# Self attention: four transposes of a step issued alternately with three value matmuls

## What was changed

In a step that has both, the four transposes and the three value matmuls are issued alternately: transpose, value, transpose, value, transpose, value, transpose. The waits that stood ahead of the transposes and of the values stand ahead of the first of each. `t` is signalled by the fourth transpose as before, `pv` by the third value matmul.

```diff
+            def turn_block(k, t):
+                return pe.transpose(bank[2 + k % 2][:, t * P:(t + 1) * P],
+                                    pr[:, k // 4 % 2, t, k % 4 * P:(k % 4 + 1) * P], ident[:, :])
+
             def turn1(i, k):
                 if k % 4 == 0:
                     reach(pe, q["p"], i * 16 + k + 4)
                 reach(pe, q["pd"], i * 16 + k - 1)
                 for t in range(QT):
-                    ins = pe.transpose(bank[2 + k % 2][:, t * P:(t + 1) * P],
-                                       pr[:, k // 4 % 2, t, k % 4 * P:(k % 4 + 1) * P], ident[:, :])
+                    ins = turn_block(k, t)
                 ins.then_inc(q["t"], 1)
...
+            def turn_and_mix1(i, k):
+                if not inside(i, k - 2, 16, 16 * PAIRS):
+                    turn1(i, k)
+                    return
+                m = k - 2
+                b, h, j = m // 8 % B, m // 4 % 2, m % 4
+                if k % 4 == 0:
+                    reach(pe, q["p"], i * 16 + k + 4)
+                reach(pe, q["pd"], i * 16 + k - 1)
+                turn_block(k, 0)
+                if m % 8 == 0:
+                    reach(pe, q["o"], i * B + m // 8 - 1)
+                    gone(pe, 0, i, m // 8 - 1, "v")
+                o = bank[4 + b]
+                pe.matmul(o, vH[:, b, h, j, :], pH[:, m % 4, :], start=(m % 8 == 0), stop=False)
+                turn_block(k, 1)
+                pe.matmul(o, vL[:, b, h, j, :], pH[:, m % 4, :], start=False, stop=False)
+                turn_block(k, 2)
+                pe.matmul(o, vH[:, b, h, j, :], pL[:, m % 4, :], start=False, stop=(m % 8 == 7))\
+                    .then_inc(q["pv"], 1)
+                turn_block(k, 3).then_inc(q["t"], 1)
+
             def self_attention(i):
                 for k in range(16):
                     v, step = k // 8, k % 8
                     scores1(i, k + 5)
-                    turn1(i, k)
-                    mix1(i, k - 2)
+                    turn_and_mix1(i, k)
```

## The program it belongs to

```python
def _attention(x, ctx, wq, wk, wv, wo, bo):
    q = (x @ wq).reshape(B, N, HEADS, DHEAD).transpose(0, 2, 1, 3)
    k = (ctx @ wk).reshape(B, M, HEADS, DHEAD).transpose(0, 2, 1, 3)
    v = (ctx @ wv).reshape(B, M, HEADS, DHEAD).transpose(0, 2, 1, 3)
    sim = jnp.einsum('bhid,bhjd->bhij', q, k) * SCALE
    attn = jax.nn.softmax(sim, axis=-1)
    out = jnp.einsum('bhij,bhjd->bhid', attn, v)
    out = out.transpose(0, 2, 1, 3).reshape(B, N, INNER)
    return out @ wo + bo
...
x = _L0_xattn_ref(x, ctx_2048, ...)
n = _layer_norm(x, ln1_g, ln1_b)
x = x + _attention(n, n, a1_wq, ...)
n = _layer_norm(x, ln2_g, ln2_b)
x = x + _attention(n, context, a2_wq, ...)
x = _geglu_ff(_layer_norm(x, ln3_g, ln3_b), ff_w1, ...) + x
```

## Where the time went without the edit

| | before |
|---|---|
| time, median of 3 runs | 876.81 us (870.84 to 877.76) |
| span of the profiled execution | 866.8 us |
| TensorE matmul busy | 793.9 us (92%) |
| TensorE weight load busy | 668.4 us (77%) |
| VectorE busy | 651.4 us (75%) |
| ScalarE busy | 544.2 us (63%) |
| GpSimd busy | 165.6 us (19%) |
| chain that ended last | PE 83%, DVE 10%, issue 4%, ACT 2%, DMA 1% |

### Profiler output for the unedited kernel

One profiled execution on the slowest core, in us unless ns is written; L12 is line 12 of the kernel. 1 busy time (PEld: TensorE's weight loads), 2 busy tenths in 40 slices (PEclk: granted clock), 3 DMA queues, 4 the chain that ended last, 5 costly groups with the idle time before them and its releaser, 6 DMA issues.

```text
span 866.8 us, 16860 instructions
## 1 busy us (share of the span) xinstructions
PE 793.9 (92%) x4694; PEld 668.4 (77%) x4694; DVE 651.4 (75%) x1653; ACT 544.2 (63%) x1576; POOL 165.6 (19%) x422
## 2 busy tenths in 40 slices
PE   7989999666999999999999999994799999999778
PEld 6449999444788888888888888873688998988667
DVE  4958888756688888788888788877677777777752
ACT  5269998224787887887887787862454454454421
POOL 4212221130202102020120202013322222222010
PEclk9999999655899999999999999996899999999979
DMA  3200000030000000000000000000000001000001
GB/s 92 30 2 2 2 0 2 0 89 1 1 20 2 20 12 8 20 0 20 2 17 20 0 20 0 4 23 17 1 22 25 26 27 28 21 21 4 1 0 31
DMA packets 29234, 13.69 MB, mean 16 GB/s; under 512 B 7474, under 2 KB 28974, under 8 KB 29198
## 3 DMA queue, kind: packets, MB, share of 16 engines
q1 hardware_dynamic: 29198, 13.26, 6.1%
HBM read 12.58 MB, written 0.66 MB: 15 GB/s over the span
## 4 chain that ended last, share of the span: by engine, by line
PE 83%; DVE 10%; issue 4%; ACT 2%; DMA 1%; POOL 0%; SPq 0%; DVEq 0%; POOLq 0%; ACTq 0%
PE bank L1539 10%; PE bank L1548 8%; PE bank L1400 5%; PE bank L1497 5%; PE bank L1561 4%; PE bank L1563 4%; PE bank L1562 4%; PE bank L1473 2%; PE bank L1475 2%; PE bank L1476 2%; PE bank L1474 2%; PE bank L1390 2%; PE bank L1673 2%; PE bank L1483 2%; PE bank L1629 2%
## 5 line engine op out<-in xcount | busy, mean ns | idle before, releaser
L1118 DVE TENSOR_TENSOR pL<-bank,pH 128x512 fp32r<-128x512 f32 x160 | 110.2, 689 | 25.4 <-ACT pH L592 20.4
L767 ACT ACTIVATE pr<-bank,nmax 128x512 f32<-128x512 f32 x160 | 110.2, 689 | 23.8 <-DVE nmax L1113 21.3
L1113 DVE TENSOR_REDUCE nmax<-bank 128x1 f32<-128x512 f32 x160 | 108.9, 681 | 6.5 <-PE bank L1539 4.3
L824 ACT ACTIVATE P<-bank,nmax 128x154 f32<-128x154 f32 x160 | 60.0, 388 | 84.5 <-DVE nmax L1173 84.5
L592 ACT ACTIVATE pH<-bank 128x512 fp32r<-128x512 f32 x160 | 95.1, 594 | 13.7 <-PE bank L1548 11.7
L1548 PEld LDWEIGHTS bank<-ident,pr 128*128 128x128 f32 x640 | 80.4, 141 | 21.7 <-issue 0.4
L1548 PE MATMUL bank<-ident,pr 128*128 128x128 f32 x640 | 96.7, 274 | 0.0
L1539 PE MATMUL bank<-kS,qS 128*128 128x512 f32 x160 | 74.7, 467 | 5.0 <-DVE qS L1098 3.0
L1561 PE MATMUL bank<-pH,vH 128*128 128x512 f32 x160 | 76.8, 480 | 0.0
L515 POOL COPY rsp<-rden 128x512 f32<-128x512 f32 x40 | 24.5, 613 | 241.4 <-DVE rden L1073 241.4
L1497 PE MATMUL bank<-w_o,oT 128*128 128x160 f32 x320 | 60.6, 313 | 9.7 <-DVE vZ2t L1197 3.9
(11 more groups left out here) (268 smaller groups left out, 2070.2 us busy)
## 6 DMA issues: line engine op xcount, KB each, us to landing
raw_o<-in_L_xattn_a_wo SPq DMA_DIRECT2D x20, 80.0 KB, 1.8
raw_q<-in_L_xattn_a_wq SPq DMA_DIRECT2D x20, 64.0 KB, 1.9
raw_k<-in_L_xattn_a_wk SPq DMA_DIRECT2D x20, 64.0 KB, 1.9
raw_v<-in_L_xattn_a_wv SPq DMA_DIRECT2D x20, 64.0 KB, 1.9
rawt_q<-in_L_xattn_a_wq SPq DMA_DIRECT2D x60, 16.0 KB, 1.7
X<-in_x SPq DMA_DIRECT2D x1, 640.0 KB, 4.5
f1raw<-in_L_xattn_ff_w SPq DMA_DIRECT2D x1, 640.0 KB, 4.6
rawt_k<-in_L_xattn_a_wk SPq DMA_DIRECT2D x10, 64.0 KB, 1.9
```

What stands on the lines that cost most here:

```text
L767: act.activation(pr[:, k // 4 % 2, k % 4, :], bank[k % 2], ACT.Exp, bias=nmax[:, k // 4 % 2, k % 4:k % 4 + 1], accum_out=den[:, k // 8 % B ...
L824: ins = act.activation(P2[:, k % 2, 2 * j + h, 0:T], bank[j][:, h * T:(h + 1) * T], ACT.Exp, bias=nmax2[:, k % 2, 2 * j + h:2 * j + h + 1] ...
L1113: dve.tensor_reduce(nmax[:, k // 4 % 2, k % 4:k % 4 + 1], bank[k % 2], AX.X, ALU.max, negate=True)\
L1118: dve.tensor_tensor(pL[:, k % 4, :], bank[2 + k % 2], pH[:, k % 4, :].bitcast(F32), ALU.subtract)\
```

## A guess before measuring

The prediction took TensorE's order of work, about 99.90% busy inside self attention, as the bound. It summed 876.81 + 0 (TensorE) + 1 (late signal) = 878 us, no change, with a range of 867 to 887 us.

## On the chip

Run time went up by 1.5%.

The changed kernel is slower: 885.17 us (median of 4 runs, 879.91 to 887.65) against 876.97 us for the kernel before (4 runs, 870.84 to 877.76); the ratio is 1.015, 95% interval 1.0088 to 1.0212. The profiled execution of the changed kernel has a span of 877.8 us against 866.8 us.

What follows compares the result with a forecast made beforehand.

Steps and rivals of the forecast that it cites:

- TensorE, 0 us: Self attention's four transposes and three value matmuls: 4 x 0.11 + 3 x 0.23 = 1.14 us a step, unchanged by alternating.
- The late signal and the exponential: Fourth transpose ends 0.70 us later; ScalarE's high part and exponential need about 1.46 us against 1.61 us, fitting barely.
- The 19.0 us: Self attention: scores already waited for the exponential 73 times in the kernel before, 19.0 us in all.
- The late signal, 1 us in all: Self attention: the fourth transpose's signal to ScalarE, 0.70 us later, was put at 1 us for the whole kernel.
- In most steps ScalarE is behind anyway: Self attention: ScalarE waited for the transposes only 27 times in 160 steps, so the later signal mostly costs nothing.
- The slower case: Late signal lengthens the scores' waits by 0.1 us in each of 160 steps, 16 us, to 893 us; slower had chance 0.20.

## Looking back

### Why the prediction was wrong

**The cause.** The kernel became slower because the signal that all four transposes of a step are done comes 0.70 us later, and in two of the 16 steps a projection hangs on it: fourth transpose of step 4, ScalarE's high part, VectorE's low part, then, next in VectorE's order, the scaled output `oT`, which the projection in step 5 reads. Steps 5 and 13 of a pair grew from 2.41 and 2.28 us to 2.79 and 2.77 us. That is 0.87 of the 0.91 us that a pair of heads grew. The 18 such steps between the first and the last scores grew by 8.0 us together, and this whole stretch from 365.0 us to 372.0 us. With only steps 4 and 12 alternated a pair took 38.02 us against 37.18 us before and 38.09 us in the changed kernel, and the kernel 884.9 us against 873.4 us; with alternation kept and `oT` computed ahead of the low part, it took 872.21 us against 873.4 us, ratio 1.0009, and the two steps took 2.15 us.

**TensorE, 0 us: right.** The prediction said that four transposes at 0.11 us and three value matmuls at 0.23 us make 1.14 us in either order. The changed kernel's group takes 1.15 us. With the values as a group ahead of the transposes, without any alternation, a pair took 37.99 us against 38.09 us: the order of the seven does not matter to TensorE, only when the last transpose ends.

**The late signal and the exponential: right.** The prediction put high part and exponential at about 1.46 us against a bare step of 1.61 us, and 1 us on the whole. The 19.0 us that it read as the scores' waits are waits of their weight loads; they fell to 12.9 us, and the matmuls themselves waited 2.0 us for the exponential in both kernels. Steps 4 and 12 did not grow (1.69 and 1.68 us before, 1.68 and 1.65 us after). With `oT` computed ahead of the low part in both orders, the alternation costs 36.82 - 36.65 = 0.17 us a pair, 1.7 us in all: for this branch, 1 us was of the right size.

**The late signal, 1 us in all: wrong, and this is the step that failed.** It followed the signal down one branch only, from ScalarE's high part to its exponential. The other branch goes through VectorE, whose program has in step 4 the low part, then the scaled output, with the projection's reader one step later. In the changed kernel that path takes 421.59 to 423.68, 2.09 us, and TensorE has only 1.61 us of its own work there; it waits 0.48 us. In the kernel before, the projection already started 0.15 us after `oT`: no slack was left. The profile before hints at this in its page, in the idle time of TensorE's weight load ahead of the projection ("issue", 10.6 us); with `oT` computed ahead of the low part and nothing else changed, 2.3 us of it were left, behind the loop. A better sum takes the 0.70 us by which the signal moves, less the time by which ScalarE was late for it in step 4 of the kernel before: the transposes ended at 415.86 and the high part started at 416.23, 0.37 us later, against 0.02 us in the changed kernel. That leaves 0.35 us. There are 19 such projections in the loop, so the sum is 6.7 us; 0.38 us (step 5) and 0.49 us (step 13) came.

**"In most steps ScalarE is behind anyway": right for the kernel before, not for the changed one, and without a price.** In steps 4 and 12 this lateness took up 0.34 and 0.25 of the 0.70 us. But ScalarE's waits for the transposes rose from 27 (11.7 us) to 93 (48.4 us): where it now waits it had been behind by less than the signal moved. With only steps 4 and 12 grouped again they stayed at 49.7 us while a pair fell to 37.33 us: a wait of an engine costs little or nothing where what stands behind it is still done before TensorE asks for it.

**The outcome.** The prediction forecast no change, 878 us within 867 to 887 us. The 885.17 us lie within that range, but that is the width of the range and not its reasoning: the interval of the ratio, 1.0088 to 1.0212, leaves out 1, so the kernel did become slower. The slower case was named with the wrong mechanism: 0.1 us in each of 160 steps, instead of 0.38 or 0.49 us in 19.

**What stays open.** The ratio of 1.015 is worth 13 us, the medians differ by 8.2 us, and the loop in the profiles by 7.0 us. Of the 11.0 us between the two profiled executions, the loop's 7.0 us are the 8.0 us of the steps with those projections, less 1.3 us in the first four steps of the first pair, whose cause is open, and 0.3 us in other steps. Of the other 4.0 us, 2.1 us ahead of the loop are of the size by which two profiles of the kernel before differ there (209.5 and 207.2 us). The 1.9 us behind the last scores repeat: 292.3 and 292.2 us in two profiles of the kernel before, 293.8 to 295.2 us in every kernel whose loop was changed. One of the 19 projections, in step 13 of the last pair, lies in this stretch. In the 60 us behind the last scores the granted clock was 0.83 in both profiles of the kernel before and 0.74 to 0.77 in the others. TensorE's matmuls are busy 41 to 43 of these 60 us in every profile; why the clock is lower in some is open. The kernel with only steps 4 and 12 grouped again shows the same: its loop takes 365.1 us, as before, and its ratio is still 1.0047 (1.0001 to 1.0093).

### What to carry to other kernels

When an order is changed so that a signal comes later, follow the signal to every reader, and from each reader to what stands next in that engine's program, until a path returns to the bounding engine. Take off what an engine on the path was late anyway. Price each path against the bounding engine's own work between the two ends, at each position of the loop, and not as an average over the loop. A product that is needed soon should not stand behind an operation that waits for a late input, if it does not depend on it.

### What the runs showed that was not expected

The order on VectorE cost the kernel before something, too. With the scaled output of steps 4 and 12 moved ahead of the low part, and nothing else changed, a pair went from 37.18 to 36.65 us and the first to last scores from 365.0 to 360.2 us, although the ratio of the whole kernel, 0.9996 (0.9954 to 1.0037), does not show a gain. The Trainium skill, "TensorE: Matmul & The Clock Gate", section "Architectural detail: the array is 16× 32×32, not 1× 128×128", calls ScalarE and VectorE strictly first in, first out; the traces agree, `oT` starting at 422.85 only behind the low part that had waited 0.77 us for ScalarE.

The loop repeats far better than the kernel. Two profiles of the kernel before give the same distance for each step within 0.006 us, while 13 executions of it on one chip ranged from 862.55 to 877.79 us. The three shortest, 862.55, 862.71 and 864.16 us, had a mean granted clock of 0.945 to 0.946; the three longest, 877.28 to 877.79 us, had 0.922 to 0.930. Inside the loop the clock was 1.00 in the windows from 300 to 500 us, before and after. So for a question about the loop, distances between repeated instructions in one trace tell more than many timings of the whole.
